# Spectral mixing of modes: one block-diagonal product for four ky, weights turned on the chip, two copies of the result

**Profile.** The page is one execution under the profiler, slowest core; times in us unless marked ns, Lnnn a source line. Parts: engine busy times, 40 slices in busy tenths (PEclk is TensorE's granted clock), DMA queues, the critical chain, the costliest instruction groups (busy, mean ns, idle before and its releaser), DMA issues.

```text
span 3422.9 us, 97389 instructions
## 1 busy us (share of the span) xinstructions
PE 3167.6 (93%) x40214; PEld 1601.8 (47%) x40214; DVE 2487.3 (73%) x4701; ACT 2008.3 (59%) x3988; POOL 55.1 (2%) x100
## 2 busy tenths in 40 slices
PE   6888888843799999999999999999999999999998
PEld 2332233233555555555555555555555555555554
DVE  4666666513488887888877888878888788888887
ACT  5666666612466665666666666656666566666665
POOL 1000000000000000000000000000000000000000
PEclk9999999956899999999999999999999999999999
DMA  9999999938788789888788888888888988888886
GB/s 403 421 406 407 405 408 407 357 61 189 234 230 229 223 229 262 238 230 225 222 260 240 231 229 231 248 240 231 234 229 236 268 231 238 232 235 229 240 236 180
DMA packets 1201345, 896.95 MB, mean 262 GB/s; under 512 B 73744, under 2 KB 1157136, under 8 KB 1168016
## 3 DMA queue, kind: packets, MB, share of 16 engines
q1 hardware_dynamic: 1195152, 885.40, 84.5%
q0 software_dynamic: 3504, 4.81, 0.5%
q10 hardware_dynamic: 2256, 0.52, 0.1%
HBM read 584.43 MB, written 306.18 MB: 260 GB/s over the span
## 4 chain that ended last, share of the span: by engine, by line
PE 82%; DMA 13%; issue 2%; DVE 1%; SPq 1%; ACT 0%; ACTq 0%; DVEq 0%
PE ps L592 41%; PE ps L551 14%; DMA arena<-in_x_dram 11%; PE ps L618 9%; PE ps L571 7%; PE ps L420 7%; PE ps L507 2%; PE ps L448 2%; PE ps L493 1%; SPq L293 1%; DMA row_spectra<-arena 1%; DMA arena<-modes_out 0%; PE ps L434 0%; DVE arena L779 0%; DMA modes_out<-arena 0%
## 5 line engine op out<-in xcount | busy, mean ns | idle before, releaser
L592 PE MATMUL ps<-arena,conv_w 64*64 64x512 f32 x12288 | 1454.5, 599 | 7.0 <-issue 7.0
L694 ACT ACTIVATE arena<-ps,bias 128x512 f32<-128x512 f32 x1024 | 703.5, 688 | 936.1 <-PE ps L592 875.5
L914 DVE SCALAR_TENSOR_TENSOR arena<-ps,neg_bias,arena 128x512 f32<-128x512 f32 x1022 | 767.2, 751 | 474.3 <-PE ps L592 426.3
L592 PEld LDWEIGHTS ps<-arena,conv_w 64*64 64x64 f32 x12288 | 433.6, 132 | 720.4 <-issue 716.7
L926 DVE TENSOR_TENSOR arena<-ps,arena 128x512 f32<-128x512 f32 x1024 | 654.7, 681 | 4.7 <-PE ps L618 4.1
L420 PE MATMUL ps<-arena,tables 128*64 128x512 f32 x2048 | 483.9, 628 | 116.9 <-DMA arena<-in_x_dram 116.9
L551 PE MATMUL ps<-arena,tables 64*128 64x256 f32 x4096 | 557.2, 392 | 17.1 <-DVE arena L904 15.8
L654 ACT ACTIVATE arena<-arena 128x512 f32<-128x512 f32 x640 | 408.1, 642 | 249.2 <-DMA arena<-in_x_dram 249.2
L618 PEld LDWEIGHTS ps<-tables,arena 64*128 64x128 f32 x8192 | 333.8, 138 | 418.1 <-issue 418.1
L711 ACT ACTIVATE arena<-ps,norm 128x256 f32<-128x256 f32 x1024 | 492.8, 567 | 2.1 <-PE ps L571 2.1
L618 PE MATMUL ps<-tables,arena 64*128 64x64 f32 x8192 | 447.4, 229 | 1.9 <-DVE arena L926 1.5
(11 more groups left out here) (68 smaller groups left out, 734.1 us busy)
## 6 DMA issues: line engine op xcount, KB each, us to landing
arena<-in_x_dram SPq DMA_DIRECT2D x256, 1024.0 KB, 16.8
arena<-in_x_dram SPq DMA_DIRECT2D x512, 512.0 KB, 6.4
out_dram<-arena SPq DMA_DIRECT2D x256, 512.0 KB, 6.3
out_dram<-arena SPq DMA_DIRECT2D x512, 256.0 KB, 4.0
row_spectra<-arena SPq DMA_DIRECT2D x16, 2048.0 KB, 14.7
arena<-row_spectra SPq DMA_DIRECT2D x64, 512.0 KB, 3.9
arena<-modes_out SPq DMA_DIRECT2D x40, 128.0 KB, 11.4
arena<-in_L_conv_W_dram SPq DMA_DIRECT2D x128, 32.0 KB, 2.0
```

What stands on the lines that cost most here:

```text
L592: last = nc.tensor.matmul(ps[4 + g][to:to + 64, :], conv[rows, m, :], moving(g, m)[rows], start=(m == 0), stop=(m == 2))
L694: nc.scalar.activation(r[g][t % 2], ps[4 + g][:, :], ACT.Relu, bias=bias[:, 0:1]).then_inc(r_done, 1)
L914: nc.vector.scalar_tensor_tensor(u[g][:, :, :, 1:P + 1], ps[4 + g][:, :].rearrange("p (a q j) -> p a q j", a=2, q=2), neg_bias[:, 0:1], gx ...
```

**Old kernel.**

- time, median of 3 runs: 3421.33 us (3421.27 to 3425.74)
- the profiled execution's own time: 3424.71 us
- its span: 3422.9 us
- PE busy: 3167.6 us, 93%
- DVE busy: 2487.3 us, 73%
- ACT busy: 2008.3 us, 59%
- POOL busy: 55.1 us, 2%
- mean granted TensorE clock: 0.965
- end of the last `x` tile's row DFT: 685.3 us
- first and last matmul of the mixing (L493): 721.25 and 779.7 us
- first matmul of the inverse row DFT (L507): 814.13 us
- first column inverse DFT (L551): 882.9 us

**Task.**

```python
def _L0_conv_ref(x, W):                     # W: (32, 32, 32, 32)
    xf = jnp.fft.rfft2(x, axes=(1, 2))
    low = xf[:, :32, :32, :]
    out_low = jnp.einsum('bxyc,xycd->bxyd', low, W.astype(xf.dtype))
    out_f = jnp.pad(out_low, ...)
    return jnp.fft.irfft2(out_f, s=(512, 512), axes=(1, 2))

def _L1_conv_ref(inputs, w, b):             # scan over rows
    def step(carry, row):
        r = jax.nn.relu(conv_row(row + carry) + b)   # 5 taps along the row
        return r, r

def _gn(v, G=16, eps=1e-5):                 # mean and variance over H, W and 2 channels
    ...

x = x + _L0_conv_ref(_gn(x), L0_conv_W)
x = x + _L1_conv_ref(_gn(x), L1_conv_w, L1_conv_b)
```

**Change tried.** Four ky of one kx are now contracted in one product over 128 partitions. The weights arrive with one ky in each partition block, the four partitions of a transfer 32 apart, and VectorE turns them in blocks of 32 x 32. The other operand, `XCB`, is block-diagonal: GpSimd zeroes it and eight transfers copy `XC` into its blocks. ScalarE's eviction is stored as it stands; VectorE makes a second, reordered copy, which goes by another DRAM tensor to the sums, and ScalarE takes the squares that VectorE took. The order of VectorE's work after the mixing, and who issues which loads, change with it.

The diff, cut to its core (new semaphores left out):

```diff
@@ -124,7 +124,8 @@
...
-    O_dram = nc.dram_tensor("modes_out", (2 * B, M, M, C), F32, kind="Internal").ap()
+    O_dram = nc.dram_tensor("modes_out", (P, M, 4, C), F32, kind="Internal").ap()
+    O_sums_dram = nc.dram_tensor("modes_out_by_ky", (2 * B, M, C, M), F32, kind="Internal").ap()
     V_dram = nc.dram_tensor("row_spectra", (H // VCH, G * 64, BG, VCH * C), F32, kind="Internal").ap()
...
@@ -154,20 +155,28 @@
...
+        XCB = region(48, 64).rearrange("p (r n) -> p r n", r=8 * B)
         sums = sb("sums", 4 * C * B)
...
-        O_part = region(16, 32)
-        spec = region(48, 32)
+        spec = region(16, 32).rearrange("p (g n) -> p g n", g=8)
+        O_part = region(112, 16)
+        O_part_sums = region(144, 16)
...
-        O = region(112, 16).rearrange("p (b n) -> p b n", b=BG)
+        O = region(48, 16).rearrange("p (b n) -> p b n", b=BG)
+        O_squares = region(32, 16).rearrange("p (b n) -> p b n", b=BG)
         prod = region(176, 4)
...
@@ -229,14 +239,6 @@
...
-        def load_modes(eng, h):
-            for ri in range(2):
-                for i in range(BG):
-                    rows = 64 * h + 32 * ri
-                    src = O_dram[2 * (BG * h + i) + ri].rearrange("kx ky d -> ky kx d")
-                    eng.dma_start(O[rows:rows + 32, i].rearrange("p (kx d) -> p kx d", d=C), src).then_inc(o_in[h], 16)
...
@@ -250,9 +252,10 @@
...
                 for ri in range(2):
-                    src = X_dram[b, 32 * ri + 8 * q:32 * ri + 8 * q + 8]
-                    dst = XC[32 * q:32 * q + 32, 2 * b + ri, :].rearrange("c (k m) -> c k m", k=8)
-                    eng.dma_start(dst, src.rearrange("k c m -> c k m")).then_inc(read, 16)
+                    for half in range(2):
+                        ky = 32 * ri + 16 * half + 4 * q
+                        dst = XC[32 * q:32 * q + 32, 2 * b + ri, P * half:P * (half + 1)].rearrange("c (k m) -> c k m", k=4)
+                        eng.dma_start(dst, X_dram[b, ky:ky + 4].rearrange("k c m -> c k m")).then_inc(read, 16)
@@ -292,32 +295,39 @@
...
-            sp.wait_ge(squared, 2 * (B * TILES - 2))
-            sp.wait_ge(z_copied, 2 * (B * TILES - 2))
-            for kx in range(M):
+            sp.wait_ge(squared, 2 * B * TILES)
+            sp.wait_ge(z_copied, 2 * B * TILES)
+            for kx in range(4):
+                for half in range(2):
+                    for k in range(4):
+                        src = spec_w.rearrange("(g x) (h q k) c d -> x h k q g (c d)", x=4, h=2, q=4)[kx, half, k]
+                        sp.dma_start(spec[8 * kx + 4 * half + k::32], src).then_inc(spec_in, 16)
+            sp.wait_ge(xcb_zero, 2)
+            for b, count in ((0, B - 1), (B - 1, 1)):
+                sp.wait_ge(xc_scaled, b + count)
                 for q in range(4):
-                    sp.dma_start(spec[32 * q:32 * q + 32, kx * 256:(kx + 1) * 256].rearrange("c (k d) -> c k d", k=8),
-                                 spec_w[kx, 8 * q:8 * q + 8].rearrange("k c d -> c k d")).then_inc(spec_in[kx // 4], 16)
+                    rows = slice(32 * q, 32 * q + 32)
+                    sp.dma_start(XCB[rows, 2 * B * q + 2 * b:2 * B * q + 2 * (b + count), :],
+                                 XC[rows, 2 * b:2 * (b + count), :]).then_inc(xcb_in, 16)
             for part in range(2):
-                sp.wait_ge(o_copied, 8 * (part + 1))
-                for q in range(4):
-                    src = O_part[32 * q:32 * q + 16, 4096 * part:4096 * (part + 1)].rearrange("r (kx n) -> r kx n", kx=16)
-                    dst = O_dram[:, 16 * part:16 * part + 16, 8 * q:8 * q + 8].rearrange("r kx k d -> r kx (k d)")
-                    sp.dma_start(dst, src).then_inc(o_stored, 16)
-            sp.wait_ge(o_stored, 128)
+                sp.wait_ge(o_copied, 4 * (part + 1))
+                sp.dma_start(O_dram[:, 16 * part:16 * part + 16].rearrange("r kx k d -> r (kx k d)"),
+                             O_part[:, 2048 * part:2048 * (part + 1)]).then_inc(o_stored, 16)
+            sp.wait_ge(o_stored, 32)
...
                         for ri in range(2):
-                            src = O_dram[2 * (BG * s + i) + ri].rearrange("kx ky d -> kx (ky d)")
+                            src = O_dram.rearrange("(a r) kx k d -> r kx a (k d)", a=8)[2 * (BG * s + i) + ri]
                             for part in range(2):
...
                                 m = 32 * (ri ^ part)
-                                sp.dma_start(LV[rows:rows + 32, i, m:m + 32, :].rearrange("p m d -> p (m d)"), src
-                                             ).then_inc(lv_in[pp], 16)
+                                dst = LV[rows:rows + 32, i, m:m + 32, :].rearrange("p (a k) d -> p a (k d)", a=8)
+                                sp.dma_start(dst, src).then_inc(lv_in[pp], 16)
...
@@ -349,7 +359,6 @@
...
-            load_modes(sp, 1)
             load_chunk(0)
...
@@ -398,8 +407,25 @@
...
-            pool.wait_ge(o_stored, 128)
-            load_modes(pool, 0)
+            for s in range(2):
+                pool.wait_ge(squared, 2 * (B * TILES - 2 + s))
+                pool.wait_ge(z_copied, 2 * (B * TILES - 2 + s))
+                nc.gpsimd.memset(region(48 + 32 * s, 32), 0.0).then_inc(xcb_zero, 1)
+            pool.wait_ge(o_sums_copied, 8)
+            for half in range(2):
+                for q in range(4):
+                    rows = slice(64 * half + 16 * q, 64 * half + 16 * q + 16)
+                    ky = 16 * half + 4 * q
+                    pool.dma_start(O_sums_dram[:, ky:ky + 4].rearrange("r k d m -> r (k d m)"), O_part_sums[rows, :]
+                                   ).then_inc(o_sums_stored, 16)
+            pool.wait_ge(o_sums_stored, 128)
+            for h in range(2):
+                for ri in range(2):
+                    rows = slice(64 * h + 32 * ri, 64 * h + 32 * ri + 32)
+                    src = O_sums_dram.rearrange("(h i ri) ky d m -> h ri ky i (d m)", h=2, ri=2)[h, ri]
+                    pool.dma_start(O[rows], src).then_inc(o_in, 16)
...
@@ -480,19 +506,19 @@
...
-            pe.wait_ge(xc_scaled, 1)
-            for e in range(16):
-                if e % 2 == 0:
-                    pe.wait_ge(spec_in[e // 2], 16 * 4 * 4)
-                wait(pe, o_copied, e - 3)
-                for n in range(16):
-                    kx, k = 2 * e + n // 8, n % 8
-                    at = C * (8 * kx + k)
-                    for q in range(4):
-                        rows = slice(32 * q, 32 * q + 32)
-                        last = nc.tensor.matmul(ps[e % 4][32 * q:32 * q + 16, C * n:C * (n + 1)],
-                                                XC[rows, :, M * k + kx], spec[rows, at:at + C],
-                                                start=True, stop=True)
+            pe.wait_ge(xcb_in, 128)
+            for g in range(8):
+                pe.wait_ge(spec_turned, g + 1)
+                for x in range(4):
+                    for k in range(4):
+                        n = 4 * x + k
+                        for half in range(2):
+                            ky = 4 * half + k
+                            at = C * (8 * x + ky)
+                            last = nc.tensor.matmul(ps[g][64 * half:64 * half + 64, C * n:C * (n + 1)],
+                                                    XCB[:, :, M * ky + 4 * g + x], spec[:, g, at:at + C],
+                                                    start=True, stop=True)
                 last.then_inc(mix_done, 1)
...
@@ -528,7 +554,8 @@
...
                 nc.tensor.matmul(ps[6][:, at], table("power0")[rows], R3[rows, 0:C * BG], start=False, stop=True)
-                ins = nc.tensor.matmul(ps[7][:, at], table("dc")[rows], O[rows, :, 0:C], start=True, stop=True)
+                ins = nc.tensor.matmul(ps[7][:, at], table("dc")[rows],
+                                       O[rows].rearrange("k b (c m) -> k b c m", m=M)[:, :, :, 0], start=True, stop=True)
                 ins.then_inc(half_summed if h == 0 else sums_done, 1)
...
@@ -663,9 +690,13 @@
...
-            for e in range(16):
-                act.wait_ge(mix_done, e + 1)
-                nc.scalar.activation(O_part[:, BANK * e:BANK * (e + 1)], ps[e % 4][:, :], ACT.Copy).then_inc(o_copied, 1)
+            for g in range(8):
+                act.wait_ge(mix_done, g + 1)
+                nc.scalar.activation(O_part[:, BANK * g:BANK * (g + 1)], ps[g][:, :], ACT.Copy).then_inc(o_copied, 1)
+            act.wait_ge(o_in, 64)
+            for i in range(BG):
+                nc.scalar.activation(O_squares[:, i], O[:, i], ACT.Square).then_inc(o_squared, 1)
...
@@ -821,17 +852,35 @@
...
+            def turn_weights(g):
+                v = spec[:, g].rearrange("p (j d) -> p d j", d=C)
+                nc.vector.transpose(v, v).then_inc(spec_turned, 1)
+            dve.wait_ge(spec_in, 512)
+            for g in range(2):
+                turn_weights(g)
             dve.wait_ge(root_done, 1)
...
-            dve.wait_ge(xc_in, 16 * 8 * (B - 1))
```

(64 more changed lines are left out.)

**Outcome.** Run time went up by 1.3%.

The kernel with the change takes 3466.26 us (3462.62 to 3469.49, 4 runs) beside 3421.99 us (3421.27 to 3425.74, 4 runs) before: a ratio of 1.0127, 95% interval 1.0109 to 1.0144. It is 44 us slower.

What follows compares the result with a forecast made beforehand. It took the change to act on a serial stretch, its mixing bound by TensorE and its instruction stream, so savings come off the end: -33 + 16 + 5 - 7 = -19 us, giving 3402 us, 8 times in 10 between 3383 and 3420.

Steps and rivals of the forecast that it cites:

- the sum of what comes ahead of the mixing: Before the mixing: ScalarE's extra loads and the copy into the blocks start the mixing about 16 us later.
- 4 us of further issues: Before the mixing: eight more loads on ScalarE's queue, 0.47 us each, delay the modes and the root by 4 us.
- 12 us of the block copy: Before the mixing: copying 2 MB into the blocks after the scaling adds about 12 us.
- The forecast's own way to a slower kernel: Copy and turns 20 us, matmuls save only 17, signs wait 12: 3433 us; chance of slower by over 0.2%: 0.10.
- The mixing itself: In the mixing: 512 matmul records instead of 2048 take 25 us instead of about 58, a gain of 33 us.
- The handoff: Between mixing and inverse row DFT: first signs wait for the sums' layout and two images' sums, a loss of 5 us.
- SyncE's shorter queue: Early inverse units: 18.94 us of loads leave SyncE's queue ahead of the first row-spectra stores, a gain of about 7 us.
- a gain of 2 us: Handoff and early inverse units together: a loss of 5 us at the signs against 7 us back from SyncE's queue.
- The forecast's sum: Whole kernel: -33 + 16 + 5 - 7 = -19 us; chance of faster by over 0.2%: 0.76.

**Why the prediction was wrong.**

The forecast was 3402 us, 19 us faster, within 3383 to 3420. Measured were 3466 us, 44 us slower. The main cause is the load of the 4 MB of weights. In the changed kernel it runs from 681.0 to 760.6 us of the span, at about 52 GB/s, and all that precedes the mixing waits behind it. With the same bytes brought to the same places by 16 transfers of eight partitions each, and nothing else changed, the load was over by 708 us and the kernel took 3413.37 us, 53 us less than the change and 0.24% less than the kernel before (ratio 0.9976, 0.9966 to 0.9985).

**The step that failed** is the sum of what comes ahead of the mixing. The forecast counted 4 us of further issues and 12 us of the block copy and put the start 16 us later, near 737 us. It had no term for the load of the weights at all, though this load also took some 77 us to issue before (128 transfers, from 664.2 to 740.9 us). There it kept ahead of the mixing: TensorE asked for it an eighth at a time, and the last eighth, issued by 740.9 us, was needed only near 773 us by the count of the matmul records. The change starts it 17 us later, after the last tile, makes every transfer carry a part of all the products' weights, and has VectorE wait for the whole of it ahead of the reciprocal, the scaling and the block copy. An earlier start, or a load that can be waited for in parts, was not run, so what each of these is worth alone stays open. The mixing started at 780.8 us, 59.6 us later than before. With the eight-partition load it started at 733.6, close to the 737 of the forecast. Counted from the end of the last tile's row DFT (685.3 us before, 682.3 in that profile) it started 15.4 us later, so the 16 us for the other costs ahead were sized rightly. The forecast's own way to a slower kernel, 3433 us by a dearer block copy, dearer turns and slower matmuls, has no such load either.

**Why the load is slow.** What counts is how many separate groups of SBUF partitions the writes reach at once, a group being four neighbours and the four that lie 32 above them. At the same 4 KB pieces, loads whose transfers reach one, two, four and eight groups moved 31, 56, 96 and 174 GB/s in the window from 683 to 700 us. The change's transfers, with four partitions 32 apart, reach two. Over the whole load the rates were 49, 53, 94 and at least 168 GB/s; that one group came so close to two was not explained by a test. The sharpest test left number, size, order, queue and DRAM places of the transfers alone and moved only the destinations from 32 apart to 4 apart (the weights then lie in wrong partitions): 3431.84 us, 34 us less, at the same DMA share of 0.25. The Trainium skill, SBUF — State Buffer, section Door 1: The DMA port swizzle, names the group: four neighbours and the four that lie 32 above them, as 0 to 3 and 32 to 35, share one of 16 ports, and partitions 64 or 4 apart lie on different ones. The trace agrees in that window, with 31, 56, 96 and 174 GB/s for one, two, four and eight ports. The number of engines was not what held the change's load. The DMA share of 0.25 fits four of 16 engines, but with the same transfers from GpSimd's queue the share rose to 1.05 to 1.12 and the rate only to 67 GB/s (3462.61 us); sent in an order that spreads them over partitions farther apart they moved 165 GB/s (3419.51 us). The Trainium skill, DMA: Bandwidth & Descriptors, section Why a DMA increments its semaphore by 16 and not by 1, lets both slowest dimensions set the number of engines, four here; the share of 0.25 agrees.

**The place of the wait** is the smaller part. With VectorE's wait for the weights and its turns moved behind the scaling, and the load left slow, the kernel took 3460.37 us, 6 us less. VectorE then waited 28.26 us for the loads of the last image's modes, which ran beside the weights, and the weights themselves landed 8 us later than in the changed kernel.

**The mixing itself.** The gain was forecast as 33 us (58 to 25) and was 21.8 us. The pauses between groups of records did go: TensorE was busy for all 36 us of a window inside it. But a record took 72 ns, where 25 us would have been 49 ns, and the granted clock stayed at 0.50, 1.2 GHz. The direction was right and the size off by 11 us. Why a record takes 72 ns and why the pauses went was not tested.

**The handoff.** Forecast was a loss of 5 us, measured 10.3 us (44.7 instead of 34.4 from the last matmul of the mixing to the first of the inverse row DFT). The sums' copy takes 12.3 us to DRAM and 15.0 us back, VectorE starts on two images' sums at 852.1 us, and the signs begin at 859.7, directly behind them. The forecast took 4.7 us for the sums of one image; they took 3.8, as the product went from 2.1 to 1.2 us, so the excess lies elsewhere. SyncE's 32 loads of the other layout, `LV`, took 38.3 us to issue instead of 15.8, now in pieces of 512 bytes, where they had 4 KB. How much either costs was not taken apart: no run changed the order or the pieces, so the split stays open.

**SyncE's shorter queue.** The forecast was that SyncE's queue sheds 18.9 us of loads ahead of the first stores of row spectra, and that this gives 7 us back. The number came out: from the first matmul of the inverse row DFT to the first column inverse DFT it is 61.3 us instead of 68.8. The mechanism did not. The 18.9 us of loads went, but the 32 loads into `LV` took 22.6 us longer to issue, so the queue's loads of the modes took 38.3 us in place of 34.7. Counted from the last matmul of the mixing, the first store of row spectra is issued after 55.3 us, where it was 53.7, and the first column inverse DFT starts after 106.0 us, where it was 103.2. That stretch looks shorter because its first matmul comes later. Handoff and early inverse units together lost 2.8 us, where the forecast had a gain of 2 us; that 7 us were met was luck.

**The sum with the load repaired.** Against the kernel before, the profile of the eight-partition kernel shows the start 12.4 us later, the mixing 21.8 us shorter, the handoff 10.0 longer, the early inverse units 7.0 shorter and the rest 3.7 shorter: 10.1 us less in all, the difference of the spans (3412.8 and 3422.9). The forecast's sum was a gain of 19 us; most of what is missing is the mixing, whose gain fell short by 11 us, and the handoff with the early units, which lost 3.0 us. The rest of the kernel, 3.4 us longer in the changed kernel's profile and 3.7 shorter in this one, moved with no cause that the traces name.

**What to carry to other kernels.**

Price every transfer that a change touches, and look at where the wait for it now stands: a load of some 80 us that kept ahead of the work, needed an eighth at a time, held everything up here once it started later and one wait for the whole stood ahead of the work. For a load to SBUF ask how many groups of partitions the transfers in flight reach, besides how many bytes and pieces they have: here eight partitions 4 apart moved 174 GB/s where four 32 apart moved 56. Read the DMA share beside the GB/s: here a share of 0.25 went with transfers to four partitions, and a share of 1.05 to 1.12 with only 67 GB/s said that more engines would not help. And count a stage from the end of the one before it as well: a stretch can look shorter only because its first instruction comes later.

**What the runs showed of the hardware that was not expected.**

- Larger pieces to fewer partitions did not make a load faster: the kernel before issued its 4 MB in pieces of 128 bytes, each transfer to 32 partitions, over 77 us, and the change's 4 KB pieces to four partitions took 80 us.
- The order of otherwise equal transfers on GpSimd's queue changed their rate from 67 to 165 GB/s.
- A load to four neighbouring partitions per transfer began at 31 GB/s and rose later, to 65 GB/s between 700 and 720 us, and to 49 GB/s over the whole; why was not tested. Transfers in flight that drift apart over different groups would do it.
- TensorE, busy without a pause for 36 us with 128 rows and 64 columns of weights for 32 moving columns, was granted 0.50 of its clock throughout, 1.2 GHz. In the kernel before, the inverse row DFT had 0.82 in the mean between 813 and 835 us, which lies between the two levels of 1.2 and 2.4 GHz, with TensorE busy for 17.7 of 22 us.
- Beside the slow load another queue issued more slowly: ScalarE's 16 loads of modes took 19.65 us to issue in the changed kernel, 10.79 us beside the load to partitions 4 apart, and 7.60 us when the load was over. Beside the small transfers of the kernel before, eight such loads took 3.9 us.
- VectorE's turn of 128 x 1024 float32 in blocks of 32 took 1.9 us.
